# Router of the first twelve cells one unit later, and the order of VectorE's work in the expert tiles

## What was changed

The router of cells 0 to 11 starts one unit later in iteration 14 (`NIT - 2`): sums, logits, exponent, top and picks move from units 0, 1, 2, 3, 4 to 1, 2, 3, 3, 5, and the scores and the top come behind the unit's scaling of k. `router_top` is cut in two (`router_scores`, `router_top`), which for the last four cells lie in steps 14 and 15, with the gates in 16. The rows of tile 0 are normalised one unit earlier, those of tiles 1 and 2 in the straight part between the iterations and the loop. The first two b2 products and `add_functions(2)` move ahead of the loop. In the loop `add_functions(n)` now stands behind the `later` parts. On ScalarE the last `o_high` comes before `functions(1)`.

```diff
--- before.py
+++ after.py
@@ -670,6 +670,8 @@
                             q_turned(i - 1)
                     if start and s in (1, 2):
                         first_turned(s + 1, 0)
+                    if isinstance(it, int) and it == NIT - 2 and s == 3:
+                        router_exp(0)
                     for j in pieces_of(it, s):
                         high_piece(it, j)
                     for where, k, _cell in gated(it, q):
@@ -677,8 +679,6 @@
                             gate_strength(k)
                     if s < CELLS:
                         kv_part(it, s)
-                    if isinstance(it, int) and it == NIT - 2 and s == 2:
-                        router_exp(0)
                     if start and s == 0:
                         first_turned(1, 0)
                         first_turned(2, 1)
@@ -764,8 +764,8 @@
             h_high(1)
             late_high(6)
             late_high(7)
+            o_high(NUNIT - 1)
             functions(1)
-            o_high(NUNIT - 1)
             a_high(0)
             for k in range(8, LATE):
                 late_high(k)
@@ -944,14 +944,18 @@
                 link(V.tensor_reduce(rt[4], r3[4], AX.X, ALU.max))
                 V.tensor_tensor(r3[1], r3[4], bc(rt[4]), ALU.subtract).then_inc(r_lgt, 1)
 
+            def router_scores(k):
+                G = homes[k]
+                rt, r3 = G["rt"], G["r3"]
+                dve.wait_ge(r_exp, k + 1)
+                link(V.tensor_reduce(rt[5], r3[2], AX.X, ALU.add))
+                link(V.reciprocal(rt[6], rt[5]))
+                link(V.tensor_tensor(r3[5], r3[2], bc(rt[6]), ALU.mult))
+
             def router_top(k):
                 G = homes[k]
                 rt, r3, pick = G["rt"], G["r3"], G["pick"]
-                dve.wait_ge(r_exp, k + 1)
-                link(V.tensor_reduce(rt[5], r3[2], AX.X, ALU.add))
-                link(V.reciprocal(rt[6], rt[5]))
                 score, rank = r3[5], r3[6]
-                link(V.tensor_tensor(score, r3[2], bc(rt[6]), ALU.mult))
                 s0, s1, s2 = (score[:, :, e] for e in range(NE))
                 c01, c02, c12 = rt[7], rt[8], rt[9]
                 V.tensor_tensor(c01, s0, s1, ALU.is_ge)
@@ -1070,9 +1074,11 @@
                 V.tensor_scalar(pick_t[k][:, 0:tiles], by_tile, 0.0, None, ALU.is_equal)
                 V.tensor_scalar(pick_t[k][:, tiles:2 * tiles], by_tile, 1.5, 1.0, ALU.is_lt, ALU.add).then_inc(tab_set, 1)
 
-            chain_steps = {(NIT - 2, 0): (router_sums,), (NIT - 2, 1): (router_logits,), (NIT - 2, 3): (router_top,), (NIT - 2, 4): (picked,),
+            chain_steps = {(NIT - 2, 1): (router_sums,), (NIT - 2, 2): (router_logits,), (NIT - 2, 3): (router_scores, router_top), (NIT - 2, 5): (picked,),
                            (NIT - 1, 0): (router_gates, row_stats), (NIT - 1, 1): (sort_rank,), (NIT - 1, 2): (sort_slots,),
                            (NIT - 1, 3): (sort_place, sort_tables)}
+
+            behind_k = (router_scores, router_top)
 
             def iteration(it, q):
                 start, final = (isinstance(it, int) and it == k for k in (0, NIT - 1))
@@ -1121,7 +1127,8 @@
                         if where == "long" and 1 <= s < CELLS:
                             gate_dot(k, s - 1, xrow)
                     for step in chain_steps.get((it, s), ()) if isinstance(it, int) else ():
-                        step(0)
+                        if step not in behind_k:
+                            step(0)
                     if s == prep + 3:
                         par = (q + 1) % 2
                         rows_turned(p, prep_dst(kvt_hi, par, gp, 0), prep_dst(kvt_lo, par, gp, 0), 0)
@@ -1136,6 +1143,9 @@
                             add_y(i - CELLS, q % 2 * CELLS + s - CELLS)
                     if s < CELLS:
                         scale_k(it, s)
+                    for step in chain_steps.get((it, s), ()) if isinstance(it, int) else ():
+                        if step in behind_k:
+                            step(0)
                     for where, k, cell in gated(it, q):
                         if where == "long" and s == 0 or where == "short" and s == CELLS - 1:
                             gate_stats(q, k, gate_row(q, cell), cell)
@@ -1148,9 +1158,8 @@
                         o_low(i - 3)
                     if since(it, s, 2):
                         p_low(i - 2)
-                    if final and s == UNITS - 1:
+                    if final and s == UNITS - 2:
                         h_rows(0)
-                        h_rows(1)
 
             def h_rows(t):
                 dve.wait_ge(xt_in[t % XBUF], 32 * (t // XBUF + 1))
@@ -1225,6 +1234,7 @@
             h_low(0)
             o_low(NUNIT - 3)
             p_low(NUNIT - 2)
+            h_rows(1)
             row_max(NUNIT - 1)
             normalise(NUNIT - 1)
             dve.wait_ge(b1_in, 16)
@@ -1240,8 +1250,13 @@
             a_low(0)
             add_functions(1)
             add_b1(2)
+            h_rows(2)
             add_y(NUNIT - 1, CELLS + 3)
+            dve.wait_ge(b2_in, 16)
+            add_b2(0)
+            add_b2(1)
             a_low(1)
+            add_functions(2)
 
             def late_stats(k):
                 dve.wait_ge(y_added, NUNIT)
@@ -1270,8 +1285,8 @@
                                                op0=ALU.mult, op1=ALU.add, accum_out=hg[:, c, e:e + 1]).then_inc(l_dot, 1)
                 return dots
 
-            later = {3: (late_stats,), 5: (late_apply,), 12: (router_sums, router_logits), 14: (router_top,),
-                     15: (router_gates,), 17: (picked, row_stats), 18: (sort_rank,), 19: (sort_slots,), 20: (sort_place,),
+            later = {3: (late_stats,), 5: (late_apply,), 12: (router_sums, router_logits), 14: (router_scores,), 15: (router_top,),
+                     16: (router_gates,), 17: (picked, row_stats), 18: (sort_rank,), 19: (sort_slots,), 20: (sort_place,),
                      21: (sort_tables,)}
             for c in range(CELLS):
                 later[6 + c] = (late_dots(c),)
@@ -1285,18 +1300,14 @@
                 if 2 < n <= STEPS:
                     a_low(n - 1)
                 if n < STEPS:
-                    if n % 2 == 0 and n // 2 + 1 < NT:
+                    if n % 2 == 0 and 2 < n and n // 2 + 1 < NT:
                         h_rows(n // 2 + 1)
-                    if n == 2:
-                        dve.wait_ge(b2_in, 16)
-                        add_b2(0)
-                        add_b2(1)
                     add_b2(n)
                 add_expert(n - 2)
-                if n < STEPS:
-                    add_functions(n)
                 for part_of in later.get(n, ()):
                     part_of(1)
+                if 2 < n < STEPS:
+                    add_functions(n)
 
         @block.tensor
         def _(pe):
@@ -1430,7 +1441,7 @@
                             pe.wait_ge(lat_lo, p + 1)
                         if s - 1 == prep + 3:
                             pe.wait_ge(ctx_lo, p + 1)
-                        if last_but_one and s in (1, CELLS + 1):
+                        if last_but_one and s in (2, CELLS + 2):
                             pe.wait_ge(r_taken, 1 + s // CELLS)
                         if since(it, s, 1):
                             turn_q(i - 1)
@@ -1476,10 +1487,10 @@
                         turn_into(first_bank[1][3], first_xn[3], lat_t)
                     if not start:
                         turn_rows(it, i, s, q)
-                    if last_but_one and s == 0:
+                    if last_but_one and s == 1:
                         pe.wait_ge(qT_set, i)
                         strength_sums(0)
-                    if last_but_one and s == CELLS:
+                    if last_but_one and s == CELLS + 1:
                         pe.wait_ge(qT_set, i)
                         picks(0)
                     if since(it, s, 4):
```

## The program it belongs to

```python
# x, ctx: (32, 64, 512); 32 heads of 128, 8 key/value heads, fp32
x = x + tanh(g_xattn) * attention(layernorm(x), ctx, Wq, Wk, Wv, Wo, q_norm_w, k_norm_w)
x = x + tanh(g_ffn)   * ffn(layernorm(x))

def ffn(h):                                   # 3 experts, top 2
    text   = mean(abs(h[:, 19:, :]), (1, 2)); vision = mean(abs(h[:, :19, :]), (1, 2))
    router_input = concatenate([h, broadcast(text / (vision + 1e-8))], -1)
    scores = softmax(router_input @ gate_w + gate_b)
    top_val, top_idx = top_k(scores, 2);      top_val = top_val / (sum(top_val) + 1e-8)
    # batch b uses, for ALL its rows, the two experts chosen at its row 0
    pre = h @ w1[e] + b1[e];  act = (tanh, gelu, silu)[e](pre);  out_e = act @ w2[e] + b2[e]
    return sum over i of top_val[..., i] * out_(top_idx[:, 0, i])
```

## Where the time went without the edit

| | |
|---|---|
| time, median of 3 runs | 1687.9 us (1687.56 to 1687.95) |
| profiled execution | 1688.89 us, span 1686.5 us |
| TensorE busy | 1656.7 us, 98% of the span |
| VectorE, ScalarE, GpSimd busy | 64%, 52%, 38% |
| chain that ended last, TensorE's share | 89% (VectorE 5%) |
| stretch 1480 to 1520 us: TensorE, VectorE busy | 39.95 and 37.83 of 40 us |
| masks' transfer (192 KB), issue to landing | 2.7 us |
| b1's transfer (768 KB, the same size as b2's), issue to landing | 6.7 us |
| twelve products into `ps_y`, start to end of the issue, usual | 2.88 us (1246.22 to 1249.10) |
| step 3: four `bn_stats` and the moments behind them (`late_stats`) | 1475.98 to 1479.33 us |
| step 5: `late_apply` | 1488.54 to 1490.54 us |
| step 6: three dots of `late_dots` | 1494.63 to 1497.29 us |
| turn of step 3's activations on TensorE starts | 1477.24 us |
| turn of step 5's activations on TensorE starts | 1489.80 us |

### Its profile

The page is one execution under the profiler, slowest core; times in us unless marked ns, Lnnn a source line. Parts: engine busy times, 40 slices in busy tenths (PEclk is TensorE's granted clock), DMA queues, the critical chain, the costliest instruction groups (busy, mean ns, idle before and its releaser), DMA issues.

```text
span 1686.5 us, 28554 instructions
## 1 busy us (share of the span) xinstructions
PE 1656.7 (98%) x8908; PEld 1408.9 (84%) x8908; DVE 1071.8 (64%) x2203; ACT 869.6 (52%) x2647; POOL 645.2 (38%) x603
## 2 busy tenths in 40 slices
PE   6999999999999999999999999999999999999998
PEld 5888888888888888888888888888878888788886
DVE  5665566565657566666666666666655676697764
ACT  4655545454645454555545554645454555644443
POOL 3443534353534343443444353435352545400000
PEclk9999999999999999999999999999999999999999
DMA  3321212121312122231312130313131223411111
GB/s 127 124 97 44 87 40 85 44 94 45 109 53 81 45 75 62 63 100 51 99 52 85 44 93 30 108 39 112 37 96 41 80 66 94 138 45 39 47 44 32
DMA packets 75819, 119.92 MB, mean 71 GB/s; under 512 B 10464, under 2 KB 27104, under 8 KB 75744
## 3 DMA queue, kind: packets, MB, share of 16 engines
q1 hardware_dynamic: 74736, 118.38, 23.2%
q10 hardware_dynamic: 1008, 0.59, 0.1%
HBM read 109.97 MB, written 8.98 MB: 71 GB/s over the span
## 4 chain that ended last, share of the span: by engine, by line
PE 89%; DVE 5%; ACT 2%; POOL 1%; issue 1%; DMA 1%; SPq 0%; DVEq 0%; ACTq 0%
PE ps_kv L1310 9%; PE ps_kv L1312 9%; PE ps_kv L1311 9%; PE ps_y L1311 6%; PE ps_y L1312 6%; PE ps_y L1310 6%; PE ps_s L1369 6%; PE ps_q L1310 6%; PE ps_q L1312 6%; PE ps_q L1311 6%; PE ps_tq L1324 3%; PE ps_tp L1351 3%; PE ps_o L1312 3%; PE ps_o L1310 3%; PE ps_o L1311 3%; PE ps_kv L1338 2%
## 5 line engine op out<-in xcount | busy, mean ns | idle before, releaser
L540 POOL TENSOR_TENSOR w_lo<-raw,w_hi 128x512 fp32r<-128x512 f32 x316 | 402.8, 1300 | 0.7 <-ACT w_hi L608 0.7
L535 POOL TENSOR_TENSOR ssq<-ssq,half 128x4 f32<-128x4 f32 x128 | 128.9, 1007 | 650.6 <-DVE ssq L833 650.6
L645 ACT ACTIVATE work<-ps_s,nmax 128x128 f32<-128x128 f32 x512 | 180.9, 366 | 281.3 <-DVE nmax L871 281.3
L1310 PE MATMUL ps_kv<-w_hi,kvt_hi 128*128 128x512 f32 x640 | 259.2, 405 | 0.3 <-DVE work L853 0.3
L1312 PE MATMUL ps_kv<-w_hi,kvt_lo 128*128 128x512 f32 x640 | 251.4, 393 | 0.0
L1311 PE MATMUL ps_kv<-w_lo,kvt_hi 128*128 128x512 f32 x640 | 250.3, 391 | 0.0
L1310 PE MATMUL ps_y<-w_hi,parts 128*128 128x512 f32 x512 | 210.1, 410 | 0.6 <-DVE parts L848 0.6
L1312 PE MATMUL ps_y<-w_hi,parts 128*128 128x512 f32 x512 | 203.5, 397 | 0.0
L1311 PE MATMUL ps_y<-w_lo,parts 128*128 128x512 f32 x512 | 203.3, 397 | 0.0
L637 ACT ACTIVATE work<-ps_kv 128x128 f32<-128x128 f32 x256 | 67.1, 276 | 225.3 <-PE ps_kv L1312 225.2
L608 ACT ACTIVATE w_hi<-raw 128x512 fp32r<-128x512 f32 x316 | 180.2, 645 | 4.1 <-DMA raw<-in_L_xattn_Wo 2.7
(11 more groups left out here) (333 smaller groups left out, 3599.4 us busy)
## 6 DMA issues: line engine op xcount, KB each, us to landing
raw<-in_L_xattn_Wq SPq DMA_DIRECT2D x128, 256.0 KB, 3.0
raw<-in_L_xattn_Wo SPq DMA_DIRECT2D x128, 256.0 KB, 2.7
raw<-in_L_xattn_Wk SPq DMA_DIRECT2D x30, 256.0 KB, 2.8
raw<-in_L_xattn_Wv SPq DMA_DIRECT2D x30, 256.0 KB, 2.8
raw<-in_L_ffn_w SPq DMA_DIRECT2D x24, 256.0 KB, 2.8
x_scratch<-y SPq DMA_DIRECT2D x4, 1024.0 KB, 6.0
y<-x_scratch SPq DMA_DIRECT2D x28, 130.0 KB, 2.6
out<-y SPq DMA_DIRECT2D x28, 128.0 KB, 2.3
```

Of the source, the lines that this page charges most:

```text
L535: pow_ = lambda out, a, n: nc.gpsimd.tensor_tensor(out, a, half[:, 0:n], ALU.pow)
L540: nc.gpsimd.tensor_tensor(piece_home(w_lo, it, j), raw_piece(it, j), as_fp32(piece_home(w_hi, it, j)), ALU.subtract).then_inc(w_lo_set, 1)
L645: last = nc.scalar.activation(prob[:, r, :], ps_s[:, r * HD:(r + 1) * HD], ACT.Exp, bias=nmax[:, r:r + 1], accum_out=rsum[:, r:r + 1])
L1310: mm(out, a_hi_, b_hi_, start=k == 0, stop=False)
```

## Timing with the edit

The kernel needs nearly the same time, 0.4% more.

The changed kernel took 1694.9 us (median of 6 runs, 1693.5 to 1695.9), the kernel before 1687.9 us (1687.0 to 1689.4): ratio 1.004, 95% interval 1.0027 to 1.0053. It is 6.9 us slower.

The account below looks back on a forecast made before the run. TensorE, busy 98% of the span, was taken to bound the kernel: 1687.9 us less 9.7 us of gains plus 7.8 us of losses gave about 1686.0 us, taken as 1685.6 us for filled idle time, range 1681 to 1689 us.

Parts of the forecast that it names:

- the loss in the loop: Tiles' loop: router parts and statistics ahead of the sum make TensorE wait, 7.8 us lost together.
- 6.0 us of gain: Iteration 14: 3.69 us wait before the router's sums and about 2.3 us of slow output products behind it go.
- the masks' transfer: Iteration 14: read as what the sums wait 3.69 us for; a unit later it has landed.
- the slower outcome that it named: Iteration 14: sums still wait 3.7 us, slow stretch stays, 6.0 us of gains fall away, 1692 us; slower by over 0.2%: 0.10.
- 2.1 us on step 3: Loop, step 3: 3.4 us of statistics ahead of a turn at 1477.24 cost 2.1 us.
- 0.8 us on step 5: Loop, step 5: 2.0 us of work put ahead costs 0.8 us.
- 4.6 us on steps 6 to 9: Loop: three dots delay the sum; TensorE waits 1.0 us, 1.3 us in odd steps, adding up to 4.6 us.
- 0.3 us on all later ones: Loop, later steps: the later router parts cost perhaps 0.3 us.
- the wait of 0.5 us for a low part: A low part behind the long top chain cost 0.5 us, counted as a gain.
- 1.8 us for the rows of tile 0: Turn of tile 0: its 1.8 us wait for normalised rows goes, as they come a unit earlier.
- 1.4 us for the sum of step 2: Turn behind `add_functions(2)`: its 1.4 us wait goes, as row and bias work no longer stands ahead.
- what the forecast took off for filled idle time: VectorE: idle time filled by the new order may save a little, taking 1686.0 us to 1685.6 us.

## Afterwards

### Why the prediction was wrong

**The main cause of the 6.9 us.** In the tiles' loop VectorE now does the last cells' router parts before it sums the two activations that TensorE waits to turn. TensorE stood nowhere between 1490 and 1520 us in the kernel before (busy 30.00 of 30 us), so each delay of the sum is a wait on the path that sets the end. With the sum alone put back ahead, the changed kernel fell from 1694.9 to 1682.3 us; with that order alone changed, the kernel before rose from 1687.8 to 1698.6 us. The rest of the change is good for about 5.5 us.

The forecast had this loss in its sum and still came out at 1685.6 us, 2.3 us faster than the kernel before. Two steps failed: it left out what the picks cost at their new place, and it counted the loss in the loop too low.

**The first step that failed: the price of the moved router.** The forecast took 6.0 us of gain from starting the router one unit later in iteration 14 (3.7 us of wait before the sums and 2.3 us of slow clock behind it) and priced only that. Its reading that the wait was for the masks' transfer was right, so the slower outcome that it named, that the sums still wait, did not come: by the turn of k near 1289 us TensorE was 6.6 us ahead. But the picks moved one unit later too. In unit 4 the projection of q and the turn of k stand between the turn of q and the picks; in unit 5 the picks follow the turn of q directly and write its bank. TensorE waited 2.35 us for ScalarE to read it and then ran eight products at the lower clock, 4.2 us together: iteration 14 gave 2.4 us instead of 6.0 us. With the picks behind the next output product, no wait was left and the kernel took 1689.9 us instead of 1694.9 us. The written order shows this: the forecast should have asked at the new place which bank the picks write and who reads it last.

**The losses in the loop: right mechanism, two terms too small.** The forecast said that the sum's delay adds up step by step, since the expert's addition follows TensorE. It put 2.1 us on step 3, 0.8 us on step 5, 4.6 us on steps 6 to 9, and 0.3 us on all later ones, 7.8 us together. For steps 3 and 5 to 9 the trace has waits of 1.99, 0.69, 0.85, 1.27, 0.84 and 1.29 us, 6.9 us together and 7.9 us start against start, where the forecast had 7.5 us: these were right. The terms that were mis-sized are two:

- A slow stretch of the clock behind the wait of step 3 was left out, though the forecast counted such a stretch in iteration 14. Eight products started 0.43 us apart, and the step lost 1.6 us more. Steps 3 to 10 lost 9.2 us in all. With the sum first in step 3 only, the kernel took 1690.8 us, 4.1 us less, and the clock stayed up. In the kernel before with only the loop's order changed the same wait brought no slow stretch, so a forecast could have priced it only as a chance.
- The router's later chains cost more than the 0.3 us forecast, which was not worked out from any row. From step 10 to the end the change lost 1.6 us, although the wait of 0.5 us for a low part (0.7 us start against start) is gone there, so that about 2.3 us came new. Three turns between 1565 and 1595 us waited 0.48, 0.21 and 0.39 us for the sum, which stands behind these chains too: 1.6 us start against start. A turn at 1555 us came 0.3 us later behind 0.12 us of idle time; about half a microsecond has no row that names it.

**The straight part: 2.0 us of 3.2 us.** For the stretch between the iterations and the loop the forecast gave 1.8 us for the rows of tile 0 and 1.4 us for the sum of step 2. Both waits are gone. But two others stand there now: 0.34 us for a low part at 1437 us, and 0.96 us for the last output parts, where the kernel before had 0.61 us. The rows of tile 1 (1.3 us on VectorE) stand between a low part and the last row maximum: the low part came 5.3 us earlier than in the kernel before, the row maximum only 4.1 us. That the 0.96 us come from this is read from the traces; no run moved these rows alone. Alone, this part made the kernel before 2.6 us faster, 1685.7 us; that run doesn't tell 2.0 from 3.2 us.

**The sum, as it came.** Iteration 14 -2.4, straight part -2.0, steps 3 to 10 +9.2, later steps +1.6: 6.4 us, where the forecast had -6.0, -3.2, +7.5 and -0.2. The forecast was 9.3 us under the measured 1694.9 us. About 3.6 us of that are iteration 14, 1.2 us the straight part, and 3.5 us the loop; 0.5 us is the scatter between traces and medians, and 0.4 us is what the forecast took off for filled idle time, of which nothing shows.

**The clock.** The Trainium skill, "TensorE: Matmul & The Clock Gate", in its section "Wait — 56ns, not 53.3ns?", gives 426.7 ns from start to start of products with 512 columns while the array is cold. The traces agree: 0.43 us behind both waits. The 215.7 ns that the same section gives for the warm array are below the 0.23 us that these traces show, where each product has a weight load of its own; for this kernel the measured 0.23 us count.

### What to carry to other kernels

Where the busiest engine never stands still, order the helper engine's work by who waits: first what the busiest engine takes next, then side work, even if the side work would fill idle time. When an operation moves to another place in an engine's order, look at what now stands directly ahead of it and at the bank that both use, and price every operation that moves with it. Count a wait of about 2 us of TensorE at up to twice its length, since a stretch of slow clock may follow: here the 1.99 us of step 3 cost 3.8 us and the 2.35 us before the picks 4.2 us.

### What the runs showed of the hardware

A wait of 2.0 to 2.4 us was enough for the granted clock to fall to its lower level, but not every time. In the changed kernel the wait of 1.99 us in step 3 brought it, and so it did with the picks behind the output product. In the kernel before with only the loop's order changed, a wait of the same length at the same place did not:

```profile
1472.00:1478.00 6.00, 4.83 (x22) 3.64 (x20) 5.11 (x14) 1.21 (x2) 0.00 (x0) 1.00 0.10 22
1478.00:1484.00 6.00, 5.18 (x25) 4.36 (x26) 4.61 (x8) 1.82 (x3) 1.39 (x1) 1.00 0.27 69
```

There TensorE stood 1.39 us up to 1470.7 us and 1.99 us up to 1478.8 us, and the clock is 1.00 throughout. The same kernel stood 2.05 us before the turn of tile 0 at 1436.8 us, and the clock stayed at 1.00 from 1434 to 1446 us. What decides it was not tried, and stays open. The wait of 2.3 us before the picks brought a slow stretch in all four kernels that have it: the changed one, the changed one with the sum put back ahead in all steps or in step 3 only, and the kernel before with only the router later.
